# Values and state in one contraction: state rows and decayed rows moved by DMA

**Trace summary.** One profiled execution on the slowest core, in us unless ns is written; L12 is line 12 of the kernel. 1 busy time (PEld: TensorE's weight loads), 2 busy tenths in 40 slices (PEclk: granted clock), 3 DMA queues, 4 the chain that ended last, 5 costly groups with the idle time before them and its releaser, 6 DMA issues.

```text
span 802.1 us, 18908 instructions; the slowest of 8 cores (799.8 to 802.1 us)
## 1 busy us (share of the span) xinstructions
PE 757.8 (94%) x7448; PEld 610.5 (76%) x7448; DVE 519.7 (65%) x1194; ACT 403.1 (50%) x740; POOL 391.9 (49%) x403
## 2 busy tenths in 40 slices
PE   3599899999999999999999999999999999998796
PEld 3458777878788777888788777878788787777685
DVE  4857945886488665966588665976578665456241
ACT  4724733395338723596338723686238742344412
POOL 2177267436753368225843467426663367232311
PEclk9889989999999999999999999999999999999999
DMA  8400000000000000000000000000000000000000
GB/s 216 156 1 2 2 1 3 2 1 2 2 1 2 9 20 2 2 1 27 2 2 2 15 14 2 2 2 27 2 2 2 2 14 2 2 14 1 10 5 13
DMA packets 9109, 11.77 MB, mean 15 GB/s; under 512 B 2192, under 2 KB 7056, under 8 KB 8896
## 3 DMA queue, kind: packets, MB, share of 16 engines
q1 hardware_dynamic: 9024, 10.58, 4.4%
HBM read 8.48 MB, written 2.10 MB: 13 GB/s over the span
## 4 chain that ended last, share of the span: by engine, by line
PE 83%; DVE 8%; issue 4%; ACT 2%; POOL 2%; DMA 1%; SPq 0%; DVEq 0%; POOLq 0%; ACTq 0%
PE bank L505 11%; PE bank L493 10%; PE bank L510 10%; PE bank L431 8%; PE bank L586 7%; PE bank L523 6%; PE bank L641 6%; PE bank L682 4%; DVE y L1201 3%; PE bank L613 3%; PE bank L601 3%; PE bank L625 3%; PE bank L476 3%; PE bank L406 2%; PE bank L572 2%
## 5 line engine op out<-in xcount | busy, mean ns | idle before, releaser
L1201 DVE SCALAR_TENSOR_TENSOR y<-bank,w_conv,y 128x256 f32<-128x256 f32 x288 | 116.6, 474 | 15.2 <-ACT y L909 15.1
L505 PE MATMUL bank<-Pb,kv 64*64 64x256 f32 x768 | 102.8, 386 | 0.1
L1284 DVE TENSOR_TENSOR Pb<-bank,M 128x512 f32<-128x512 f32 x96 | 65.5, 684 | 41.5 <-PE bank L493 27.3
L1613 POOL TENSOR_TENSOR x2E<-x,expG 128x512 f32<-128x512 f32 x32 | 40.8, 1276 | 81.5 <-PE bank L510 52.6
L909 ACT ACTIVATE y<-bank,w_conv 128x256 f32<-128x256 f32 x96 | 39.4, 472 | 81.7 <-PE bank L431 81.7
L505 PEld LDWEIGHTS bank<-Pb,kv 64*64 64x64 f32 x768 | 46.6, 132 | 42.5 <-issue 16.8
L1293 DVE SCALAR_TENSOR_TENSOR x<-bank,qT 128x512 f32<-128x512 f32 x64 | 43.8, 685 | 40.6 <-PE bank L510 38.4
L493 PE MATMUL bank<-x,kT 128*128 128x256 f32 x256 | 67.5, 387 | 2.1 <-DVE x L1293 2.1
L856 ACT ACTIVATE xn<-xres,ln_nb,ln_rs 128x256 f32<-128x256 f32 x64 | 34.2, 594 | 66.5 <-POOL ln_nb L1573 66.5
L431 PE MATMUL bank<-xT_hi,w_qkv_lo 128*128 128x260 f32 x192 | 61.3, 319 | 4.6 <-DVE y L1201 3.4
L1641 POOL TENSOR_TENSOR R<-kv,wlast 128x1024 f32<-128x1024 f32 x30 | 57.4, 1915 | 13.0 <-PE bank L523 13.0
(11 more groups left out here) (170 smaller groups left out, 1846.4 us busy)
## 6 DMA issues: line engine op xcount, KB each, us to landing
xres<-in_x SPq DMA_DIRECT2D x8, 256.0 KB, 3.1
out_x<-xres SPq DMA_DIRECT2D x8, 256.0 KB, 2.2
w_o<-in_w_o SPq DMA_DIRECT2D x1, 1024.0 KB, 8.7
expG<-in_w_qkv SPq DMA_DIRECT2D x3, 256.0 KB, 4.8
oT<-in_w_qkv SPq DMA_DIRECT2D x3, 256.0 KB, 5.7
uT<-in_w_in SPq DMA_DIRECT2D x1, 512.0 KB, 9.2
sg<-in_w_in SPq DMA_DIRECT2D x1, 512.0 KB, 9.0
w_out<-in_w_out SPq DMA_DIRECT2D x1, 512.0 KB, 8.7
```

The source lines that it names most:

```text
L505: mm = pe.matmul(psum(use)[hs, p * REP * CT:(p + 1) * REP * CT], kv[hs, n % 2, p, t, m, :], Pb[hs, Pi, p * REP:(p + 1) * REP, :], start=p ...
L1201: ins = dve.scalar_tensor_tensor(acc, psum(("qkv", c))[:, i + 1:i + 1 + BT], w_conv[:, c, i:i + 1], acc, ALU.mult, ALU.add)
L1284: dve.tensor_tensor(Pb[:, i], product(use), chunk_of(M, t), ALU.mult)\
L1613: return pool.tensor_tensor(dst[:], src, expG[:, :, t * CT:(t + 1) * CT], ALU.mult)
```

**Old kernel.**

| what | us |
|---|---|
| three runs | 803.83, 907.85, 925.63 |
| profiled execution, its time | 804.36 |
| its span, slowest core (all: 799.8 to 802.1) | 802.1 |
| TensorE matmul busy | 757.8 (94%), 7448 instructions |
| TensorE weight load busy | 610.5 (76%) |
| VectorE busy | 519.7 (65%) |
| ScalarE busy | 403.1 (50%) |
| GpSimd busy | 391.9 (49%) |
| granted TensorE clock, mean | 0.989 |

**Task.**

```
def step(carry, inp):
    Hkk, Hkv = carry
    qt, kt, vt, gt = inp
    d = jnp.exp(gt)[..., None, None]
    Hkk = d * Hkk + kt[..., :, None] * kt[..., None, :]
    Hkv = d * Hkv + kt[..., :, None] * vt[..., None, :]
    xq = qt
    for _ in range(N_CHEB):                    # 2
        xq = qt - CHEB_DAMP * jnp.einsum('bhk,bhkl->bhl', xq, Hkk)
    ot = jnp.einsum('bhk,bhkv->bhv', xq, Hkv)
    return ((Hkk, Hkv), ot)
```

**Patch.** The two parts of `apply` become one contraction over 128 rows. For each head, one half of the partitions of `W` holds the chunk's keys and values and the other half the state; `Z` holds the masked scores opposite the decayed rows in the same way. Heads therefore swap halves in the turned keys and values and in the masks. ScalarE copies keys and values into `W` (`kv_rows`), the state comes there by two DMAs a chunk, and the decayed rows of the lower half come to their place in `Z` by a DMA for each round. VectorE masks in two operations of 64 partitions, the second behind that DMA. `head_rows` gets 64 more columns, so that the decays are spread a second time, with the halves swapped, ahead of the masks. Only the first chunk of a sequence, which has no state, keeps a contraction over 64 rows. `Hst`, `kv`, `before` and the convolution's ring `y` shrink by one buffer or are shared, the split of the state-space layer's input goes from GpSimd to VectorE, and the order of the operations on all engines, the places in PSUM and the idle matmuls of the last steps (96 before, 101 after) are new.

```diff
-        kv = sb("kv", [P, 2, NPAIR, NC, 2, DH])
+        kv = sb("kv", [P, NPAIR, NC, 2, DH])
...
-        Pb = sb("Pb", [P, 3, NT, CT])
+        Z = sb("Z", [P, 3, 2, NT, CT])
         x1 = sb("x1", [P, NT, CT])
         x2 = sb("x2", [P, NT, CT])
-        qE = sb("qE", [P, NT, CT])
-        x1E = sb("x1E", [P, NT, CT])
-        x2E = sb("x2E", [P, NT, CT])
         R = sb("R", [P, NPAIR, REP, 2 * DH])
-        Hst = sb("Hst", [P, 2, NT, 2 * DH])
+        Hst = sb("Hst", [P, NT, 2 * DH])
+        W = sb("W", [P, 2, 2, NT, 2 * DH])
...
+            def move_rows(i, t, n):
+
+                sp.wait_ge(*(q_scaled, x1_scaled, x2_scaled)[i].at(n, t + 1))
+                sp.dma_start(Z[0:DH, i, 0], Z[0:DH, i, 1]).then_inc(x_moved[i].sem, 16)
+
+            def move_state(t, n):
+
+                if t == 0 and n % BPS == 0:
+                    return
+                for p in range(NPAIR):
+                    sp.wait_ge(*(drained((f"Hs{p}", t - 1), n) if t else drained((f"Hs{p}", NC - 1), n - 1)))
+                sp.wait_ge(*(filled(("O", t - 2), n) if t >= 2 else filled(("O", NC - 2 + t), n - 1)))
+                for h, hs in halves:
+                    sp.dma_start(W[hs, t % 2, h], Hst[hs]).then_inc(h_moved.sem, 16)
...
             def add_mask(g, n):
 
                 use = ("mask", g)
+                if n == 0:
+                    pe.wait_ge(*tables_ready.at(0, 3))
+                pe.wait_ge(*g_steps.at(n, 3 + 2 * NJ))
                 pe.wait_ge(*fill(use, n))
+                for e in range(2):
+                    pe.matmul(psum(use)[:, e * BT:(e + 1) * BT], head_rows[:, 2 * g + e, DH:], g2[:],
+                              start=e == 0, stop=False, skip_group_check=True)
                 pe.matmul(psum(use)[:], ident_b[:], causal[:].unsqueeze(1).broadcast_to([P, 512 // CT, CT]),
                           start=False, stop=True, skip_group_check=True).then_inc(full_sem(use), 1)
...
-            def apply(name, m, Pi, scaled, t, n):
+            def apply(name, m, Pi, t, n):
 
                 use = (name, t)
 
                 starts = t == 0 and n % BPS == 0
                 pe.wait_ge(*fill(use, n))
-                for p in range(NPAIR):
-                    for h, hs in halves:
-                        mm = pe.matmul(psum(use)[hs, p * REP * CT:(p + 1) * REP * CT], kv[hs, n % 2, p, t, m, :],
-                                       Pb[hs, Pi, p * REP:(p + 1) * REP, :], start=p == 0, stop=starts and p == NPAIR - 1,
-                                       skip_group_check=True)
-                for i in range(0 if starts else NT):
-                    for _, hs in halves:
-                        mm = pe.matmul(psum(use)[hs, i * CT:(i + 1) * CT], Hst[hs, t % 2, i, m * DH:(m + 1) * DH],
-                                       scaled[hs, i, :], start=False, stop=i == NT - 1, skip_group_check=True)
+                if starts:
+                    for p in range(NPAIR):
+                        for h, hs in halves:
+                            mm = pe.matmul(psum(use)[hs, p * REP * CT:(p + 1) * REP * CT], kv[across(h), p, t, m, :],
+                                           Z[across(h), Pi, h, p * REP:(p + 1) * REP, :], start=True, stop=True)
+                else:
+                    for i in range(NT):
+                        for h, hs in halves:
+                            mm = pe.matmul(psum(use)[hs, i * CT:(i + 1) * CT], W[:, t % 2, h, i, m * DH:(m + 1) * DH],
+                                           Z[:, Pi, h, i, :], start=True, stop=True)
                 mm.then_inc(full_sem(use), 1)
...
+            def kv_rows(t, n):
+
+                act.wait_ge(*k_normed.at(n, 1))
+                act.wait_ge(*drained("vt", n))
+                act.wait_ge(*(filled(("O", t - 2), n) if t >= 2 else filled(("O", NC - 2 + t), n - 1)))
+                for h, _ in halves:
+                    src = kv[across(h), :, t].rearrange("s p m d -> s p (m d)").unsqueeze(2)
+                    ins = act.activation(W[across(h), t % 2, h].rearrange("s (p i) e -> s p i e", p=NPAIR),
+                                         src.broadcast_to([DH, NPAIR, REP, 2 * DH]), ACT.Copy)
+                ins.then_inc(kv_copied.sem, 1)
...
-                dve.tensor_tensor(Pb[:, i], product(use), chunk_of(M, t), ALU.mult)\
-                   .then_inc(free_sem(use), 1)
+                for h, _ in halves:
+                    rows = across(h)
+                    if h:
+                        dve.wait_ge(*x_moved[i].at(n, t + 1))
+                    ins = dve.tensor_tensor(Z[rows, i, h], product(use)[rows], chunk_of(M, t)[rows], ALU.mult)
+                ins.then_inc(free_sem(use), 1)
...
+            def xf_rest(m):
+
+                use = ("xt", 3)
+                dve.wait_ge(*xf_split.at(m, 1))
+                dve.tensor_tensor(xf_lo[:, :, HALO:], psum(use).rearrange("p (k t) -> p k t", k=DK), xf_hi[:, :, HALO:],
+                                  ALU.subtract).then_inc(free_sem(use), 1)
...
-            def scale_rows(dst, src, t):
-
-                return pool.tensor_tensor(dst[:], src, expG[:, :, t * CT:(t + 1) * CT], ALU.mult)
+            def scale_rows(i, src, t):
+
+                return pool.tensor_tensor(Z[:, i, 1], src, expG[:, :, t * CT:(t + 1) * CT], ALU.mult)
...
-                t0, n0 = (t - 1, n) if t else (NC - 1, n - 1)
                 if t == 0:
                     decays_spread(n)
-                for p in range(NPAIR):
-                    pool.wait_ge(*drained((f"Hs{p}", t0), n0))
-                pool.wait_ge(*filled(("O", t0), n0))
+                pool.wait_ge(*states_moved(n, t))
                 dec = expG[:, :, (t + 1) * CT - 1:(t + 1) * CT].broadcast_to([P, NT, 2 * DH])
-                pool.tensor_tensor(Hst[:, (t + 1) % 2], Hst[:, t % 2], dec, ALU.mult).then_inc(h_decayed.sem, 1)
+                pool.tensor_tensor(Hst[:], Hst[:], dec, ALU.mult).then_inc(h_decayed.sem, 1)
```

More of the change, by code:

```diff
@@ L261, in hybrid_block_kernel @@
         h_decayed = stage("h_decayed", NC)
+        kv_copied = stage("kv_copied", NC)
+        h_moved = stage("h_moved", 0)
+        x_moved = [stage(f"x{i}_moved", NC, 16) for i in range(3)]
         o_sq = stage("o_squares", NC)
@@ L264, in hybrid_block_kernel @@
         o_root = stage("o_scale_root", 1)
-        f_prev = {i: stage(f"ffn{i}_before", 2) for i in (2, 4)}
+        f_prev = {i: stage(f"ffn{i}_before", 3) for i in (2, 4)}
         f_mix = {i: stage(f"ffn{i}_mixed", 3) for i in (2, 4)}
@@ L316, in hybrid_block_kernel, with states_moved, across @@
         out_dram = out.rearrange("b (q j p) d -> (b q) p j d", q=BPS, p=P)
+        def states_moved(n, t):
+            return h_moved.sem, 32 * (n * NC + t - n // BPS)
         halves = [(0, slice(0, DH)), (1, slice(DH, P))]
+        def across(h):
+            return halves[1 - h][1]
         qkv_stage = [t[:].rearrange("p i t -> p (i t)")[:, 0:QKV * P] for t in (expG, oT)]
@@ L374, in store, with step @@
                 sp.dma_start(out_dram[m], xres[:, q]).then_inc(x_stored[q].sem, 16)
+            def move_rows(i, t, n):
[3 more added lines that the diff above has]
+                if t == 0 and n % BPS == 0:
+                    return
+                for p in range(NPAIR):
[3 more added lines that the diff above has]
+                    sp.dma_start(W[hs, t % 2, h], Hst[hs]).then_inc(h_moved.sem, 16)
+            def step(n):
+                newest, one_back, two_back, three_back = at_work(n)
+                m, l, h = n - 1, n - 2, n - 3
+                if one_back:
+                    move_state(1, m)
+                    move_rows(0, 1, m)
+                    move_rows(2, 0, m)
+                    move_rows(1, 1, m)
+                    move_rows(0, 2, m)
+                    move_state(2, m)
+                    move_rows(2, 1, m)
+                    move_rows(0, 3, m)
+                    move_rows(1, 2, m)
+                    move_state(3, m)
+                    move_rows(1, 3, m)
+                    move_rows(2, 2, m)
+                    move_rows(2, 3, m)
+                if newest:
+                    move_state(0, n)
+                    move_rows(0, 0, n)
+                if three_back:
+                    store(h)
+                if newest:
+                    move_rows(1, 0, n)
+                if three_back:
+                    load(h + 4)
             load(0)
@@ L384, in _ @@
                 load(n)
[L385 to L388, removed]
+            blocks(sp, step)
             for q in range(BPS):
@@ L475, in spread @@
                 for e in range(2):
-                    mm = pe.matmul(psum(use)[:, e * BT:(e + 1) * BT], head_rows[:, 2 * g + e, :], src[:],
-                                   start=e == 0, stop=name == "bc" and e == 1,
+                    mm = pe.matmul(psum(use)[:, e * BT:(e + 1) * BT], head_rows[:, 2 * g + e, 0:P], src[:],
+                                   start=e == 0, stop=e == 1,
                                    skip_group_check=True)
@@ L690, in step @@
```

(149 more changed lines are left out.)

380 lines of the change are left out of this document (170 added, 210 removed), and 20 rows, old and new, of the table PLACES_OF.

**After the run.** The kernel now needs 2.7% less time.

The changed kernel is faster by 2.75%: the ratio of its times to those of before is 0.9725, with a 95% interval of 0.9683 to 0.9767. The profiled execution took 781.48 us (before 804.36), with a span of 779.7 us (before 802.1). Both kernels also had executions in which one die ran longer at a lower granted clock (803.8 to 804.3 us after, 907.85 and 925.63 us before); the ratio leaves those out, and so do the ratios that follow.

A forecast was written before the change was run, and what follows sets the result against it. The prediction took TensorE to bound the steady part: 804 - 96 + 12 + 6 = 726 us, plus 12 us for what is not covered, gave 738 us, with 8 chances in 10 for 715 to 775.

The forecast's parts named there:

- Removed: 96 us, from 90 products at 1.07 us: On TensorE, the separate values part leaves 90 of the 96 products with values and state, at 1.07 us each: 96 us.
- The joined product keeps the pace of the state part, 6 us lost: On TensorE, state matmuls with 128 rows instead of 64 take 34 to 40 ns: nothing to 17 us lost, 6 likely.
- The second spread, 12 us: On TensorE, 64 more matmuls that spread the decays for the masks add 12 us.
- VectorE comes near but does not pass TensorE: VectorE reaches 590 of some 730 us through the halved masked product and the split; no engine passes TensorE.
- Scale, move, mask: 4 us that must be covered, with 92 us feared if a quarter is not: Scaling, moving and masking decayed rows needs 4 us covered; uncovered at a quarter of 90 products, 818 us; slower: 0.03.
- 12 us for what is not covered, and the end keeps its chain: Allowance of 12 us for what other work in the new order does not cover; the tail keeps its chain.
- The sum: TensorE's sum after the change: 804 - 96 + 12 + 6 = 726 us.

**Why the prediction was wrong.**

The prediction was 738 us, with a range of 715 to 775; measured were 781.5. The direction was right, and it ended outside the range, with about a third of the forecast gain.

**The main cause.** The change pays because it takes the separate values part off TensorE, which sets the steady steps: a full one fell from 91.7 to 84.1 us. But that part was not worth what it was busy, and about half of what it was worth did not come out, in the main because it had been covering waits. With the values part alone left out of the kernel before, and nothing added, the kernel took 762.1 us, so 43 us of the predicted 96 came out (ratio 0.9467). TensorE's idle time rose from 44.3 to 68.4 us, and groups that stayed took longer from start to start (the state part 98.8 us for 92.0, the projections 84.7 for 79.8). In the changed kernel 22 us are left of these 43; what it adds took the rest back.

**Removed: 96 us, from 90 products at 1.07 us. This step failed twice.** First in its size: 1.07 us is busy time, which counts the tail of the last matmuls that the next group overlaps. From start to start a values part took 0.92 us, so 83 us for 90. Second in its assumption that a kernel whose TensorE is 100% busy has no waits behind that busy time. It has them, covered by independent work; the values part was such work, since in the fixed order it ran while VectorE corrected and GpSimd scaled: without it TensorE waited 9.7 us for the corrected rows (before: 2.1) and 5.5 us for scaled ones (before: none). Of the 10.9 us that it took in a full step, only 7.1 came out when it was left out alone (91.7 to 84.6 us).

**The joined product keeps the pace of the state part, 6 us lost: right.** It took 99.4 us from start to start for the 93.7 of the state part, 35.9 ns per matmul by busy time against 34. The prediction had chosen 6 between nothing and 17, so that it met the size so closely is in part luck. The Trainium skill's page "TensorEngine Tiling (Array Packing)", section "Available Configurations", lists 128 rows by 64 columns as a configuration of two tiles; the trace agrees in that the 2880 instructions of this product ran in that shape.

**The second spread, 12 us: nearly right.** It took 14 us from start to start, and with it alone left out the changed kernel gained 8.6 us (ratio 0.9618 for 0.9725).

**VectorE comes near but does not pass TensorE: right on the sums, wrong on what follows.** It came to 589.3 us for the predicted 590. ScalarE came to 450.2, not 473: the copies took 67.7 us as taken, but the rest of its work came to 20 us less. An engine below TensorE's sum was treated as free. It is not: with one masked operation of 128 partitions in place of two, and no row moves, the changed kernel gained about 13 us (ratio 0.9564), the steady steps falling from 84.1 to 83.1 us and start and end by some 5 us each. About half of this is the second operation, by the run of the next step. The Trainium skill's page "VectorE: DVE Perf Modes", in the section on the TRN2 errata, gives an fp32 `tensor_tensor` add of N elements per partition (N+151)/0.96 ns, and 691 ns as measured for 512. The trace agrees within 1% for the masked product: 688 ns for 64 partitions and 684 for 128. So cutting by partitions doubles the work, 65.5 us before and 132.2 after.

**Scale, move, mask: 4 us that must be covered, with 92 us feared if a quarter is not: covered for the most part.** The prediction took 3.1 us for the move, from transfers of 256 KB of the input; the 128 KB of a row move landed in 2.2 us. With the moves left out and two masked operations kept, the time did not fall (ratio 0.9720), but two cores at a lower clock (0.955 and 0.956) set it. Cores 4 to 7, at the same clock in both kernels, ended some 7 us earlier (median 772.0 us for 779.2). So the row moves cost about 7 us, and not the 92 that were feared. The moves of the state were not taken out by themselves, nor were ScalarE's copies: GpSimd stood idle for 30.8 us until states had landed (3.8 us each), and whether any of this reached TensorE is not shown.

**12 us for what is not covered, and the end keeps its chain: the term that was too small.** TensorE's idle time rose by 23.4 us, from 44.3 to 67.7. Some 14 us of this fall in the first 200 us (TensorE busy for 160.7 us there, before 174.3), where few other layers are in work to fill the gaps. With it came a term that the sum did not have at all: the clock. Between 40 and 60 us the chain of the first block left TensorE waiting again and again:

```profile
46.53 2.05 PE L557 MATMUL bank<-qT,kT 128*128 128x256 f32 x4 [1.53 <-DVE M L1355]
50.16 1.97 PE L570 MATMUL bank<-Z,kv 64*64 64x256 f32 x8 [1.58 <-DVE Z L1378]
52.06 3.78 PE L588 MATMUL bank<-R,kD 128*128 128x512 f32 x4
58.50 1.08 PE L570 MATMUL bank<-Z,kv 64*64 64x256 f32 x8 [0.69 <-DVE Z L1378]
```

Here the matmuls of a new state (L588) last 3.78 us; they last 1.88 us in the steady part. The windows of 10 us from 40 us (span; TensorE, weight load, VectorE, ScalarE, GpSimd busy us; granted clock; DMA share, GB/s):

```profile
40.00:50.00 10.00, 6.33 (x16) 3.42 (x15) 4.74 (x8) 7.51 (x14) 5.34 (x5) 0.50 0.06 13
50.00:60.00 10.00, 8.74 (x28) 4.30 (x28) 4.73 (x11) 2.61 (x3) 4.79 (x5) 0.69 0.29 66
60.00:70.00 10.00, 7.84 (x56) 5.13 (x56) 6.06 (x10) 2.99 (x4) 8.44 (x8) 0.83 0.23 54
```

0.50 is the lower of the two levels, 1.2 GHz. In the kernel before, the same stretches had 0.79, 1.00 and 1.00. The mean clock of the first 200 us was 0.86 and 0.93, before 0.95 and 0.97: 13 us of full clock less, though TensorE was not busy through all of it. With idle matmuls in the gaps of the first two blocks, and all work kept, the time fell by about 6 us (ratio 0.9653), and seven of eight cores of its profiled execution by about 9. So the clock is some 6 to 9 of the 13 us by which the start was behind.

**The sum, put right** from the trace of after: 804 - 83 + 14 + 6 = 741, and 23 us of idle time and up to 13 of low clock bring it to roughly 777, against 781.5. TensorE's busy time fell by 45.8 us and not by these 63, because the groups that were to stay as they were took longer too: from start to start the projections 85.7 us for 79.8, the new states 58.5 for 54.2, the score products 87.2 for 84.2. How much of this is the low clock and how much the waits was not taken apart. The other way round, from the runs: 43 us by the removal alone, less 13 for the halved mask with its moves, less 9 for the second spread, leaves 21, and 22 were measured. That this comes so close is partly luck: the sum leaves out the 6 us of the joined product and the 6 of the low clock, and no run shows that its terms add up, as removal was measured in the old order of operations and the additions in the new. How much the new order itself gives or takes was not tried apart.

**What to carry to other kernels.**

Price a short group of matmuls from its start to the start of the next group, not by its busy time, and treat an engine that is 100% busy as one that may be covering waits: before counting on the whole of a removed term, take the term out alone and look at the idle time that appears. Splitting a VectorE operation by partitions costs it a second time, and costs the kernel even where VectorE is not the fullest engine. Where the first blocks run with little else to fill the gaps, look at the granted clock there; idle matmuls in those gaps gave 6 us with no other change. And compare cores of equal clock before calling a part free: the time of the slowest core hid the 7 us of the row moves.

**What was not expected of the hardware.**

- A longer chain in the first block cost clock as well as waits: a new state's four matmuls took 3.78 us at a granted 0.50 for 1.88 us at full clock, in a stretch in which TensorE had stood idle for 1.53 and 1.58 us before the two groups ahead of them.
- Raising the clock in the first block alone moved the dip: the clock of the first 100 us rose from 0.86 to 0.97, that of the second 100 fell from 0.93 to 0.90, and the time showed no clear gain (778.3 to 787.4 us). Cores of one run differ in this: with idle matmuls in the first two blocks core 2 had a mean clock of 0.977 and ended at 774.7 us, the other seven 0.984 to 0.986 and at most 769.8.
- SBUF to SBUF moves of 28 MB in all took the DMA traffic of the steady part to 45 to 54 GB/s (before: 7). The row moves, 12.6 MB of them, cost some 7 us, and none of it in the steady steps: without them these stayed at 83.7 to 84.1 us on cores 2 to 7.
